# Sparse graph attention, 512 rows a core: two neighbours of each row kept in its own partition, one block of pairs for the rest, plain f32 products, loads issued without waits

### What is the reference?

```python
mask = adj.astype(jnp.float32) + jnp.eye(n, dtype=jnp.float32)
q = (h @ Wq.T + bq).reshape(n, N_HEADS, D_K)      # k and v likewise
scores = jnp.einsum('nhd,mhd->hnm', q, k) / jnp.sqrt(jnp.float32(D_K))
scores = jnp.where(mask[None, :, :] == 0, jnp.float32(-1000000000.0), scores)
attn = jax.nn.softmax(scores, axis=-1)
ctx = jnp.einsum('hnm,mhd->nhd', attn, v).reshape(n, D_MODEL)
attn_out = ctx @ Wo.T + bo
h1 = _layer_norm(h + attn_out, ln1_g, ln1_b)
ff = jax.nn.relu(h1 @ W1.T + b1) @ W2.T + b2      # 256 -> 1024 -> 256
h2 = _layer_norm(h1 + ff, ln2_g, ln2_b)
```

### What was edited?

- Near neighbours. The first one found in the left half of a row and the one of the highest index among the others are no longer pairs: their x rows are gathered straight to the row's own partition, as soon as each index is known. Their scores and weighted values need no 0/1 products; GpSimd adds them to the row's own.
- Rest. All further neighbours of a tile share one block of 128 pairs instead of three blocks; more than 128 of them raise the flag.
- Plain f32. The splits into f32r parts go away, with the copies and subtractions that made them; each product takes f32 operands. The part of the score that comes from the key bias is folded into 8 further columns of Wq (`fold_bk`).
- Bias rows are loaded once, to one partition, and TensorE spreads them with a product by ones (`qk_over`, `tail_over`), instead of a load that repeats them for 128 partitions.
- All loads are issued at the start with no wait between them, the adjacency of tile 0 ahead of the weights and x.
- The PSUM ring has two banks instead of four; two banks hold near K and near V. `hid`, `y` and `z` have two buffers each. The first norm's scaling moves from ScalarE to VectorE. Every engine's step list is new.

```diff
+REST = SLOTS - 2
+NEAR = 2
...
 TENSOR_STEPS = steps("""
-    qkv:0 qkv:1 prefix:0 list:0 qkv:2 spread_T:0 qx:0.0 turn:0.0 turn:0.1 qx:0.1 qx:0.2 prefix:1 kv:0.0 list:1 turn:0.2
-    qkv:3 kv:0.1 turn:1.0 kv:0.2 qx:1.0 kv:1.0 qx:1.1 back:0 turn:1.1 spread_T:1 prefix:2 qx:1.2 turn:1.2 mxe:0 kv:1.1
-    list:2 ctx:0 spread_T:2 kv:1.2 ctxT:0 qx:2.0 turn:2.0 wo:0 turn:2.1 qx:2.1 back:1 turn:2.2 kv:2.0 kv:2.1 h1T:0 mxe:1
-    qx:2.2 kv:2.2 prefix:3 ff1:0.0 list:3 ff1:0.1 ctx:1 qx:3.0 qx:3.1 qx:3.2 back:2 ctxT:1 spread_T:3 turn:3.0 mxe:2
-    wo:1 turn:3.1 kv:3.0 turn:3.2 ctx:2 h1T:1 kv:3.1 kv:3.2 ctxT:2 ff1:1.0 wo:2 back:3 ff2:0 mxe:3 ff1:1.1 ctx:3 h1T:2
-    ctxT:3 ff1:2.0 wo:3 ff2:1 h1T:3 ff1:2.1 flags:0 ff1:3.0 ff2:2 ff1:3.1 ff2:3
+    qk_over:0 tail_over:0 turn:0.0 own_kv:0 own_q:0 own_kv:1 prefix:0 own_q:1 own_kv:2 list:0 qx:0 own_q:2 turn:0.1
+    turn:1.0 own_kv:3 spread_T:0 own_q:3 prefix:1 spread_T:1 list:1 near_v:0.0 near_k:0.0 turn:1.1 turn:0.2 near_k:0.1
+    rest_kv:0 near_v:0.1 turn:1.2 turn:2.1 near_k:1.0 back:0 rest_kv:1 turn:2.0 prefix:2 qx:1 mxe:0 turn:3.0
+    near_k:1.1 ctx:0 near_v:1.0 list:2 near_v:1.1 near_k:2.0 near_k:2.1 ctxT:0 back:1 qx:2 wo:0 mxe:1 turn:2.2
+    spread_T:2 prefix:3 rest_kv:2 list:3 turn:3.1 qx:3 spread_T:3 ctx:1 near_k:3.0 back:2 near_k:3.1 near_v:2.0 mxe:2
+    h1T:0 turn:3.2 near_v:2.1 ctxT:1 ff1:0.0 wo:1 ff1:0.1 rest_kv:3 ctx:2 ff2:0 ctxT:2 back:3 h1T:1 near_v:3.0 wo:2
+    mxe:3 ff1:1.0 ff1:1.1 ctx:3 near_v:3.1 h1T:2 ff2:1 ctxT:3 ff1:2.0 wo:3 ff1:2.1 h1T:3 flags:0 ff2:2 ff1:3.0 ff1:3.1
+    ff2:3
 """)
...
+LOADS = steps("""
+    adj:0.0 adj:0.1 wq:0 wkv:0 xT:0 adj:1.0 adj:1.1 adj:2.0 adj:2.1 wo:0 x_own:0 adj:3.0 adj:3.1 w1:0 w2:0
 """)
...
+        near_k, near_v = bank[0:2]
+        ring_p = bank[2:4]
...
-            for t in range(2, T):
-                sp.wait_ge(gathered[t - 2][NB - 1], 16)
-                load_rows(t)
-            sp.wait_ge(gathered[T - 2][NB - 1], 16)
-            sp.dma_start(w1[:, :, :], w1T).then_inc(w1_in, 16)
-            sp.dma_start(w2[:, :, :], w2T).then_inc(w2_in, 16)
...
-            act.dma_start(qk_b[:, :], qk_rows.partition_broadcast(P)).then_inc(qk_rows_in, 16)
+            act.dma_start(rows[0:1, 0:2 * D], qk_rows.unsqueeze(0)).then_inc(qk_in, 16)
+            act.dma_start(rows[0:1, 2 * D:8 * D], tail_rows.unsqueeze(0)).then_inc(tail_in, 16)
...
+            def gather_near(t, k):
+
+                if k == 0:
+                    pool.wait_ge(found, 2 * t + 1)
+                    gather(t, 0, raw[:, t, 0:1])
+                else:
+                    pool.wait_ge(near_ready, t + 1)
+                    gather(t, 1, near_idx[:, t:t + 1])
+
+            def gather_rest(t):
+                pool.wait_ge(idx_ready, t + 1)
+                gather(t, 2, idx[:, t:t + 1])
...
+            def add_rows(t):
+
+                pool.wait_ge(near_weighed, t + 1)
+                st.wait()
+                st.mark(nc.gpsimd.tensor_tensor(wv[:, t % 2, 0, :], wv[:, t % 2, 0, :], wv[:, t % 2, 1, :], ALU.add))
+                st.wait()
+                nc.gpsimd.tensor_tensor(wv[:, t % 2, 0, :], wv[:, t % 2, 0, :], wv[:, t % 2, 2, :], ALU.add).then_inc(row_sum, 1)
...
+            def fold_bk(_):
+
+                bk = bk_b
+                both = prod[:, T - 1, 0:KD, :]
+                dve.wait_ge(wq_in, 16)
+                dve.wait_ge(rows_done, 2)
+                st.mark(nc.vector.tensor_tensor(both, wqkv[:, :, 0:D], bk.unsqueeze(1).to_broadcast([P, KD, D]), ALU.mult))
+                st.wait()
+                for k in range(KD):
+                    st.mark(nc.vector.tensor_reduce(wqkv[:, k, D:QW], heads(both[:, k, :]), AX, ALU.add))
+                dve.wait_ge(q_bias_ready, 1)
+                st.mark(nc.vector.tensor_tensor(rest_prod[:, :], bk, q_bias[:, 0:D], ALU.mult))
+                st.wait()
+                nc.vector.tensor_reduce(q_bias[:, D:QW], heads(rest_prod[:, :]), AX, ALU.add).then_inc(bk_folded, 1)
...
+            def near_product(t):
+
+                dve.wait_ge(q_added, t + 1)
+                dve.wait_ge(near_k_done, 2 * t + 2)
+                nc.vector.tensor_tensor(prod[:, t, 1:3, :], near_k.rearrange("p (k d) -> p k d", k=NEAR),
+                                        QB[:, t, 0:D].unsqueeze(1).to_broadcast([P, NEAR, D]), ALU.mult).then_inc(near_k_read, 1)
...
+            def weigh_near(t):
+
+                dve.wait_ge(near_exp, t + 1)
+                dve.wait_ge(near_v_done, 2 * t + 2)
+                nc.vector.tensor_tensor(wv[:, t % 2, 1:3, 0:D].rearrange("p k (h d) -> p k h d", h=H),
+                                        near_v.rearrange("p (k h d) -> p k h d", k=NEAR, h=H),
+                                        each_head(wv[:, t % 2, 1:3, D:QW], P, NEAR, H, DK), ALU.mult).then_inc(near_weighed, 1)
...
-            def wkv_lo_(k):
-
-                pool.wait_ge(wkv_hi_ready, 1)
-                nc.gpsimd.tensor_tensor(wkv_lo[:, k, :], wqkv[:, k, D:3 * D], wkv_hi[:, k, :].bitcast(F32), ALU.subtract).then_inc(wkv_lo_ready, 1)
...
+            def own_kv(t):
+                pe.wait_ge(wkv_in, 16)
+                pe.wait_ge(xT_in, 16)
+                if t >= 2:
+                    pe.wait_ge(own_read, t - 1)
+                for k in range(KD):
+                    nc.tensor.matmul(own_kv_p[t % 2], xTs[:, k, t * P:(t + 1) * P], wqkv[:, k, KV:KV + 2 * D], start=(k == 0), stop=(k == KD - 1))
+
+            def own_q(t):
+                pe.wait_ge(bk_folded, 1)
+                pe.wait_ge(tail_ready, 3)
+                pe.wait_ge(xT_in, 16)
+                if t >= 2:
+                    pe.wait_ge(own_read, t - 1)
+                for k in range(KD):
+                    ins = nc.tensor.matmul(own_q_p[t % 2], xTs[:, k, t * P:(t + 1) * P], wqkv[:, k, 0:QW], start=(k == 0), stop=(k == KD - 1))
...
-            def kv(t, k):
-
-                i = t * NB + k
-                pe.wait_ge(wkv_lo_ready, KD)
-                if not last_tile(t):
-                    pe.wait_ge(x_lo_ready[0], i + 1)
+            def near_keys(t, k):
+
+                pe.wait_ge(ring_read, ring("turn", t, k) + 1)
+                if t == 0:
+                    pe.wait_ge(own_read, T)
                 else:
-                    pe.wait_ge(x_lo_ready[1], k + 1)
-                dst = ring_bank("kv", t, k)
-                parts = [(a, w, c) for a, w in ((xgT_hi, wkv_hi), (xgT_hi, wkv_lo), (xgT_lo, wkv_hi)) for c in range(KD)]
-                for n, (a, w, c) in enumerate(parts):
-                    ins = nc.tensor.matmul(dst, a[:, i % 2, c, :], w[:, c, :], start=(n == 0), stop=(n == len(parts) - 1))
+                    pe.wait_ge(near_k_read, t)
+                for c in range(KD):
+                    ins = nc.tensor.matmul(near_k[:, k * D:(k + 1) * D], xgT[:, t, k, c, :], wqkv[:, c, KV:KV + D], start=(c == 0), stop=(c == KD - 1))
+                ins.then_inc(near_k_done, 1)
+
+            def near_values(t, k):
+                pe.wait_ge(ring_read, ring("turn", t, k) + 1)
+                if t == 0:
+                    pe.wait_ge(own_read, T)
+                else:
+                    pe.wait_ge(near_weighed, t)
+                for c in range(KD):
+                    ins = nc.tensor.matmul(near_v[:, k * D:(k + 1) * D], xgT[:, t, k, c, :], wqkv[:, c, KV + D:KV + 2 * D], start=(c == 0), stop=(c == KD - 1))
+                ins.then_inc(near_v_done, 1)
+
+            def rest_pairs(t):
+                pe.wait_ge(ring_read, ring("turn", t, 2) + 1)
+                dst = ring_bank("rest_kv", t)
+                for c in range(KD):
+                    ins = nc.tensor.matmul(dst, xgT[:, t, 2, c, :], wqkv[:, c, KV:KV + 2 * D], start=(c == 0), stop=(c == KD - 1))
                 ins.then_inc(ring_done, 1)
...
+                pe.wait_ge(rest_weighed, t + 1)
                 if t > 0:
                     pe.wait_ge(y_ready, t)
-                for k in range(NB + 1):
-                    if k < NB:
-                        pe.wait_ge(weighed, t * NB + k + 1)
-                    else:
-                        pe.wait_ge(weighed_self, t + 1)
-                    ins = nc.tensor.matmul(ctx_p[:, 0:QBW], ident[:, :] if k == NB else rows_of[:, t % 2, k, :].bitcast(F32),
-                                           weighed_v[:, t % 2, k, :], start=(k == 0), stop=(k == NB))
-                ins.then_inc(ctx_done, 1)
+                else:
+                    pe.wait_ge(own_read, T)
+                nc.tensor.matmul(ctx_p, rows_of[:, t % 2, :], wv[:, t % 2, 3, :], start=True, stop=True).then_inc(ctx_done, 1)
```

More of the change, by code:

```diff
@@ L50 @@
+    ff1:3.0 ff1:3.1 root2:2 root2:3
 """)
 VECTOR_STEPS = steps("""
[L52 to L55, removed]
@@ L56 @@
-    sum:3.1 sum:3.2 score:3 norm1:2 max:3 less:3 weigh:3 norm2:0 ctxn:3 norm1:3 flags:0 norm2:1 norm2:2
-    flags2:0 norm2:3 norm2b:3
+    find:0.0 find:0.1 fold:0 near_key:0 rest_keys:0 find:1.0 pairs:0 find:1.1 near_key:1 index:0 rest_keys:1 find:2.0
```

(111 more changed lines are left out.)

660 lines of the change are left out of this document (314 added, 346 removed).

### Where does the old version spend its time?

One profiled execution on the slowest core, in us unless ns is written; L12 is line 12 of the kernel. 1 busy time (PEld: TensorE's weight loads), 2 busy tenths in 40 slices (PEclk: granted clock), 3 DMA queues, 4 the chain that ended last, 5 costly groups with the idle time before them and its releaser, 6 DMA issues.

```text
span 132.7 us, 1697 instructions; the slowest of 8 cores (131.2 to 132.7 us)
## 1 busy us (share of the span) xinstructions
PE 95.0 (72%) x466; PEld 73.3 (55%) x466; DVE 80.9 (61%) x220; ACT 66.7 (50%) x168; POOL 59.7 (45%) x85
## 2 busy tenths in 40 slices
PE   0003965197699664889879779789999899799800
PEld 0001432154676353657667669647989598699600
DVE  1000389979789299995999886598765625104050
ACT  3000389303639584477649156584755646634510
POOL 7200039426946994755855747173005440052310
PEclk9999999657779999856999999999999999999996
DMA  3689999952098219901239601100000001001011
GB/s 51 179 203 341 356 333 296 254 203 79 2 316 336 64 44 249 343 5 27 57 109 264 259 0 48 30 0 0 0 0 0 5 0 42 0 5 40 5 62 29
DMA packets 3998, 15.39 MB, mean 116 GB/s; under 512 B 782, under 2 KB 1807, under 8 KB 2704
## 3 DMA queue, kind: packets, MB, share of 16 engines
q1 hardware_dynamic: 3120, 13.89, 32.6%
q0 software_dynamic: 576, 1.06, 2.9%
q10 hardware_dynamic: 288, 0.27, 0.8%
HBM read 15.21 MB, written 0.52 MB: 119 GB/s over the span
## 4 chain that ended last, share of the span: by engine, by line
PE 36%; DVE 31%; DMA 12%; issue 9%; POOL 5%; ACT 1%; SPq 1%; DVEq 0%; POOLq 0%; ACTq 0%
DMA adjb<-in_adj 12%; PE ps L1011 10%; PE ps L1000 8%; DVE raw L653 7%; PE ps L966 5%; PE ps L934 4%; POOL work L429 4%; DVE work L751 3%; PE ps L983 2%; PE ps L897 2%; DVE spread L688 2%; PE ps L913 2%; DVE hitv L662 2%; DVE st L766 1%; DVE found_k L664 1%
## 5 line engine op out<-in xcount | busy, mean ns | idle before, releaser
L883 PE MATMUL ps<-wqkv,xTs 128*128 128x512 f32 (+1 forms) x32 | 16.1, 661 | 13.3 <-DMA xTs<-in_xT 12.3
L482 ACT ACTIVATE work<-adjb 128x2048 uint8<-128x2048 int32 x8 | 15.4, 1919 | 12.5 <-DMA adjb<-in_adj 12.4
L883 PEld LDWEIGHTS ps<-wqkv,xTs 128*128 128x128 f32 x32 | 7.8, 256 | 20.5 <-issue 18.3
L653 DVE FIND_INDEX8 raw<-ones,adjb 128x8 uint32<-128x2056 int32 x8 | 18.3, 2294 | 0.0
L429 POOL DMA_INDIRECT work<-in_x,idx x12 | 12.4, 1030 | 10.4 <-DVE idx L701 8.2
L1000 PE MATMUL ps<-h1T,w 128*128 128x128 f32 x128 | 16.0, 278 | 0.8 <-ACT h1T L551 0.8
L1000 PEld LDWEIGHTS ps<-h1T,w 128*128 128x128 f32 x128 | 15.0, 192 | 1.1 <-ACT h1T L551 1.1
L1011 PE MATMUL ps<-w,xTs 128*128 128x256 f32 x64 | 14.5, 380 | 0.0
L1011 PEld LDWEIGHTS ps<-w,xTs 128*128 128x128 f32 x64 | 11.9, 190 | 1.5
L560 ACT ACTIVATE xTs<-ps,col 128x128 f32<-128x128 f32 x32 | 9.1, 369 | 6.5 <-PE ps L1011 3.5
L530 ACT COPY work<-ps 128x512 f32<-128x512 f32 x12 | 6.9, 586 | 7.3 <-PE ps L934 6.4
(11 more groups left out here) (125 smaller groups left out, 211.5 us busy)
## 6 DMA issues: line engine op xcount, KB each, us to landing
adjb<-in_adj SPq DMA_DIRECT2D x8, 1024.0 KB, 13.6
w<-in_w1T SPq DMA_DIRECT2D x1, 1024.0 KB, 7.4
w<-in_w2T SPq DMA_DIRECT2D x1, 1024.0 KB, 9.5
wqkv<-in_wqkvT SPq DMA_DIRECT2D x1, 768.0 KB, 8.4
tail_b<-in_tail_rows SPq DMA_DIRECT2D x1, 768.0 KB, 22.1
xTs<-in_xT SPq DMA_DIRECT2D x1, 512.0 KB, 10.9
xr<-in_x_own SPq DMA_DIRECT2D x1, 512.0 KB, 20.9
out_rows<-ob SPq DMA_DIRECT2D x4, 128.0 KB, 1.7
```

The costliest lines, as they stand in the source:

```text
L482: nc.scalar.activation(junk, adjb[:, i * UW:i * UW + HALF], ACT.Square, accum_out=sq[:, i:i + 1]).then_inc(squared, 1)
L653: nc.vector.max_index(raw[:, t, b * FOUND:(b + 1) * FOUND], ones8[:, :], adjb[:, i * UW:(i + 1) * UW]).then_inc(found, 1)
L883: ins = nc.tensor.matmul(dst, xTs[:, k, t * P:(t + 1) * P], wqkv[:, k, c0:c1], start=(k == 0), stop=(k == KD - 1))
```

### What were the times without the change?

| what | value |
|---|---|
| time of three runs | 135.73, 136.95, 137.52 us, median 136.95 |
| span of the profiled execution (slowest core) | 132.7 us; the other cores 131.2 to 132.4 |
| PE busy | 95.0 us, 72% of the span |
| DVE busy | 80.9 us, 61% |
| ACT busy | 66.7 us, 50% |
| POOL busy | 59.7 us, 45% |
| granted TensorE clock, mean of core 0 | 0.927 |
| moved by DMA | 15.39 MB, mean 116 GB/s |

### What was expected?

Bounds: VectorE's first search waiting for tile 0's adjacency until 18.2 us, and the last context at 104.7 us, 28 us from the end. Forecast: 96 + 24 less 3 gives span 117; times lie 3 to 5 above: 120 us, range 110 to 130.

### Faster or slower?

Run time went down by 8.7%.

| | before | after |
|---|---|---|
| time, us | 136.0 (135.5 to 137.5) | 124.2 (123.7 and 124.6) |
| ratio after / before | | 0.9135, 95% interval 0.9035 to 0.9234 |
| span of the profiled execution, us | 132.7 | 122.9 |
| busy PE / DVE / ACT / POOL, us | 95.0 / 80.9 / 66.7 / 59.7 | 93.0 / 69.4 / 52.9 / 44.6 |
| moved by DMA, MB | 15.39 | 14.86 |

The kernel is 8.7% faster.

A forecast was written before the change was run, and what follows sets the result against it.

The forecast's parts named there:

- The searches start 9 us earlier, and VectorE, as densely busy as before, brings the last context 8 us forward: Head: tile 0's adjacency loaded first starts searches some 9 us earlier; at VectorE's same density the last context comes near 96 us.
- slower gathers as a way to a slower kernel: Strongest way to slower: unspaced loads delay gathers, TensorE waits for ScalarE, f32 doubles at half clock: 140 us; slower 0.07.
- VectorE's work hardly shrinks, 75 us ahead of the last context: VectorE loses key-bias sums and small steps but gains others; 75 us of work kept ahead of the last context.
- Plain f32 wins little on TensorE, 22 us instead of 25: K and V on TensorE: twelve blocks cost about 22 us in plain f32 against 25 us in f32r.
- TensorE falls from 95 to about 82 us: TensorE's busy time: context products save about 8 us, queries to pairs another 6, spreading bias rows costs 3.
- The tail takes 24 us: Behind the last context: loads end by about 45 us, one more second product (3.5 us) fits ahead, 24 us remain.
- Fewer hand-overs between engines, 3 us less: In each tile's chain: fewer hand-overs between engines take about 3 us off the span, from 120 to 117 us.

### Why was the prediction right about the direction and the range, and where its steps failed?

**The main cause.** The kernel is faster mainly because TensorE has less to do per tile once the pipeline runs. Cut the span at the norming of the first and of the last tile's context: the stretch ahead of the first was 62.6 us before and 63.8 after, the one between them 42.1 and 35.6, the one behind the last 28.0 and 23.5. In the middle stretch TensorE was busy 37.7 of 42.1 us before and 34.0 of 35.6 us after, and those 34.0 us hold 2.9 us of a second feed-forward product that the kernel before did later. What went away are mainly the products that carry weighted values back to rows (6.5 us of that stretch before, 1.8 after) and queries to pairs (2.6 and 1.3). Putting the number of these products back in the changed kernel, with nothing added on any other engine, took the time from 124.2 to 131.5 us, that is 7.3 of the 11.8 us gained, and the middle stretch from 35.6 to 40.1 us with TensorE 99% busy. VectorE's load in that stretch fell as well, from 33.9 to 24.6 us. With the products back VectorE still had only 24.7 us there, so its smaller load does not give the short stretch by itself; whether the stretch could be as short with VectorE's old load, no run shows. Nor is the source of the other 4.5 us settled; the kernel before with plain f32 for K and V alone gained 2.2 us.

**The searches start 9 us earlier, and VectorE, as densely busy as before, brings the last context 8 us forward: wrong, and the largest miss.** The first search did start earlier, at 8.8 us instead of 15.6, 6.9 us and not 9. The last context came 5.3 us earlier (99.4 us instead of 104.7), but all of that was won in the middle: the first context came at 63.8 us, 1.2 us later than before. VectorE did not set the pace: from its first search to the last context it was busy 61.8 of 90.6 us (68%), against 73.5 of 89.1 us (82%) before. The head start was used up by the gathers. They run beside loads that keep the DMA engines full until 43 us, and took 8.3 us (median of those for the first neighbour) instead of 2.5 us; TensorE takes its steps in order and stood idle 14.5 us ahead of the turns of gathered rows. A second hold-up lay on GpSimd: the index for the second neighbour of tile 0 was known at 17.6 us, but its gather stands behind an addition that needs the row's own queries, and was issued at 28.0 us. With the own projections moved ahead of the turns one run read 123.1 us, hardly less: TensorE just met the next gather, of 9.5 us. The forecast had named slower gathers as a way to a slower kernel, but charged nothing for them in its sum.

The new loads are thus no gain by themselves. The kernel before became 8 us slower with them (144.1 us, all of it ahead of the first context), though there its first search hardly started earlier (15.0 us), as it waited for another small load, so that kernel had the cost without the benefit. In the changed kernel both parts of the new loads pay. With the weights back ahead of the adjacency, and still no waits, the first search started 4.1 us later and the kernel took 128.7 us, 4.5 us more. With the old waits put back as well it took 147.4 us, another 18.7 us, because there the next adjacency hangs on a gather that comes late in each tile. But the waits would have been a price of the new tiling: their removal is what the new tiling needs, and its gain over the kernel before comes mainly from TensorE.

**VectorE's work hardly shrinks, 75 us ahead of the last context: wrong.** VectorE was busy 62.7 us ahead of the last context (38.05 + 24.61), and 69.4 in all, down from 80.9. The largest falls are in the steps that turn what a search found into keys (6.7 to 2.4 us), in weighing the values (7.1 to 5.4 us) and in the splits of gathered rows (1.8 us to nothing). No run shows that the 11.5 us less shortened anything by themselves.

**Plain f32 wins little on TensorE, 22 us instead of 25: wrong, it costs.** The 25 us added up three groups whose instructions overlap in time; counted once, the split products took 20.7 us. The plain ones take 23.2 us in the changed kernel, and 26.1 us in the kernel before with plain f32 for K and V alone, where TensorE's busy time rose from 95.0 to 98.5 us. That kernel was faster all the same, 133.4 us (ratio 0.983): ScalarE, GpSimd and VectorE had less splitting to do, and the gain lay ahead of the first context.

**TensorE falls from 95 to about 82 us: wrong in size.** It fell to 93.0. The context products gave the 8 us of the forecast (10.3 to 2.4 us); those that carry queries to pairs gave 3.0 us (5.7 to 2.7) and not 6; K and V rose by 2.5 us where 3 less were forecast; and spreading the bias rows took 7.5 us instead of 3, all of it in the first 13 us, where TensorE would have been idle. The row's own projections cost what they did (16.1 and 16.2 us). This is also why the total misleads: what counted was TensorE's work behind the first context, which fell from 57.4 to 50.7 us.

**The tail takes 24 us: right in size (23.5 us), wrong in its reason.** The forecast said that the early feed-forward weights let one more second product go ahead of the last context. The tail is as short, 23.4 us, in the changed kernel with the weights asked for only after the third tile's gathers, and it stays 27.7 us in the kernel before with its weights early. What is left as the reason is the new step list of TensorE together with the room in the middle stretch; no run took that step list apart from the rest.

**Fewer hand-overs between engines, 3 us less: not measured apart.** TensorE's idle time in the middle stretch fell from 4.4 to 1.6 us, which is of that size, but no run shows what it came from.

So the forecast took 15.7 us off the span (132.7 to 117): 8.7 ahead of the last context, 4 in the tail, 3 for hand-overs. The measured 9.8 us are 5.3 and 4.5. The direction and the tail's size were right; that the time came within the range (120 us forecast, 124.2 measured) is in part luck, since the 6.5 us won in the middle stood in for the 8.7 us expected of earlier searches. What stays open is how much of the middle's gain comes from each removed kind of product, whether VectorE's smaller load was needed for it, and what the kernel would reach with gathers that don't compete with the bulk loads; none of these was tried.

### What carries over to other kernels?

A load asked for earlier is only worth what the transfers behind it don't lose: when small gathers depend on what was loaded first, bulk loads that follow without a gap can take back what the earlier start and the spaced loads had given. Read the gain of a change stretch by stretch, cut at the same event of both traces, before crediting any part of it; here the stretch that the earlier loads aimed at gave nothing over the kernel before. A wait that spaces loads is tied to a tiling: when the tile's gathers move to a later point of it, the same wait can turn into a serial chain. And groups of a pipelined engine that alternate overlap in time: to compare what a step costs in two kernels, take its line as a whole, with overlaps counted once.

### What did the runs show of the hardware that I had not expected?

- A gather of 128 rows of 1 KB took 2.1 to 2.9 us in the kernel before, beside spaced loads, and 7.6 to 8.9 us in the kernel after beside loads without a gap (DMA share 0.99 from 3 to 43 us); with the own projections first one took 11.4 us. Once the loads had landed it took 3.0 to 3.1 us again. The Trainium skill says in "DMA: Bandwidth & Descriptors", section "Queues, rings and completion order", that each DMA engine takes turns between the queues that have work, a packet at a time, so a gather on its own queue need not wait for all that was queued before it. The trace agrees as far as it goes: the gather of 29.3 us landed at 38.2 us, while the bulk loads, all asked for before 25.1 us, went on to 47.1 us. Beside them it still took three to four times as long.
- The issue of a load can itself block: on SyncE one issue of 1 MB took 7.2 us and the three behind it 2.7 to 2.9 us each, where the eleven ahead of them took 0.4 to 1.4 us, with 8 MB asked for ahead of them. No engine waited for them here.
- The granted clock of a stretch and the pace of its products can differ. The two f32 products of 512 columns (four instructions) at 20.7 us took 3.6 us, against 2.1 us for the same two at 25.9 us and 1.9 us at 28.9 us, and the profile gives that stretch a granted clock of 1.00 (2.4 GHz), while the same two at 38.8 us took 3.6 us at a granted clock of 0.50 (1.2 GHz). Both followed idle time of TensorE that a gather had caused. Three stretches (length, busy us and instructions of PE, PEld, DVE, ACT and POOL, granted clock, DMA share, GB/s):

```profile
20.60:24.40 3.80, 3.80 (x7) 1.73 (x6) 1.90 (x1) 0.00 (x0) 0.00 (x0) 1.00 1.00 349
25.80:28.00 2.20, 2.20 (x8) 1.14 (x7) 0.00 (x0) 1.21 (x4) 0.73 (x1) 1.00 0.91 325
38.70:42.20 3.50, 3.50 (x7) 1.33 (x6) 0.00 (x0) 0.37 (x1) 0.00 (x0) 0.50 0.97 290
```
